# Two direct groups between the two batches of layer 0, and weights at another offset

## The chip, the cores and the metric

One core of one Trainium2 chip. The metric is the device time of one execution in microseconds, as the median of several.

## The reference

All arithmetic is float32. `x` is 2 x 1024 x 256. Layer 0 is a dense layer whose weights are picked by category; layer 1 is one picked expert and two shared experts (256 to 1024, relu, back to 256), mixed by a softmax gate that is computed from the first token.

```python
# layer 0
x = x + einsum('bsd,bdh->bsh', x, W[cat_ids]) + b[cat_ids][:, None]
# layer 1
s0 = relu(x @ swi[0]) @ swo[0];  s1 = relu(x @ swi[1]) @ swo[1]
eo = relu(x @ wi[type_label]) @ wo[type_label]          # one expert per batch
gate_in = concatenate([eo[:, 0], s0[:, 0], s1[:, 0]], -1)
w = softmax(relu(gate_in @ g1) @ g2)
x = x + eo * w[:, 0] + s0 * w[:, 1] + s1 * w[:, 2]
```

## The kernel before

Every operand of a matmul is split into a high half (rounded to float32r) and a low half (the rest), and each product is three matmuls: high by high, high by low, low by high. Tokens come in four tiles of 512 (two per batch), and the experts run as 6 passes of 4 groups (24 groups, `j`), each pass over a pair of tiles. Groups 0 and 1 ("direct") form their four hidden tiles from plain products over tiles of batch 0; later groups use Strassen-Winograd sums of weights (`s1` to `s4`) and of tokens (`t`). ScalarE makes the high halves of weights and the relu, VectorE the low halves of hidden tiles, GpSimd the weight sums and the low halves of weights. TensorE's program fixes the order of the beginning: warm-up, layer 0 of batches 0 and 1, direct group 0, direct group 1 with group 0's outputs in between, then group 2. Group `j`'s outputs are interleaved with group `j + 1`'s products.

Of the kernel before, what the change touches and what calls it, by code (L numbers as in the profile page):

```python
# [18 lines left out]
WARMUP = 18  # L19
# [4 lines left out]
RAW_A21, RAW_WO, RAW_A11, RAW_A12, RAW_A22, RAW_S = 0, 128, 640, 768, 896, 1024  # L24
# [11 lines left out]
N = len(PASSES) * GROUPS  # L36

# [6 lines left out]
def build(nc, x_t, cat_w, cat_b, mlp_w, mlp_ids, cat_ids, g1, g2, out_t):  # L44
# [8 lines left out]
    with ExitStack() as ctx:  # L53
# [31 lines left out]
        mix = sb("mix", [P, B, 3])  # L85


        with ExitStack() as early:
            x_hi = sb("x_hi", [P, B, HALVES, DC, TOK], F32R, early)
            x_lo = sb("x_lo", [P, B, HALVES, DC, TOK], F32R, early)  # L90
            w_raw = sb("w_raw", [P, B, DC * D], F32, early)
            w_hi = sb("w_hi", [P, B, DC * D], F32R, early)
            w_lo = sb("w_lo", [P, B, DC * D], F32R, early)
        y = sb("y", [P, KEPT, 2, DC * TOK])
        h_hi = sb("h_hi", [P, 2, 4, TOK], F32R)
        h_lo = sb("h_lo", [P, 2, 4, TOK], F32R)
# [10 lines left out]
        w_loaded = [sem(f"w_loaded{b}") for b in range(B)]  # L107
        bias_loaded = sem("bias_loaded")
        staged_loaded = [sem(f"staged_loaded{i}") for i in range(2)]
        g_loaded = sem("g_loaded")  # L110
# [56 lines left out]
        def load_x(eng, b):  # L167
            for t in range(HALVES):
                for d in range(DC):
                    eng.dma_start(x1_part(b, t, d), x_t[b][:, d, t * TOK:(t + 1) * TOK]).then_inc(x_loaded[b][t][d], 16)  # L170

        def load_group(eng, bank, j):
            eng.dma_start(staged[:, j % 2, 0:RAW_S],
                          mlp_w[bank, j % GROUPS:j % GROUPS + 1].rearrange("a k p n -> p (a k n)")
                          ).then_inc(staged_loaded[j % 2], 16)
# [16 lines left out]
        def _(sp):  # L192
            def load_layer0(b):
                cat = sp.value_load(cat_ids[0:1, b:b + 1], min_val=0, max_val=CATS - 1)
                sp.dma_start(w_raw[:, b, :], cat_w[bass.ds(cat, 1)].rearrange("a p d n -> p (a d n)")).then_inc(w_loaded[b], 16)
                sp.dma_start(bias[:, b, :], cat_b[bass.ds(cat, 1)].rearrange("a p d -> p (a d)")).then_inc(bias_loaded, 16)

            load_layer0(0)
            load_x(sp, 1)
            load_layer0(1)  # L200
            for q, (kind, _) in enumerate(PASSES):
# [11 lines left out]
                if q == 0:  # L213
                    sp.dma_start(g1_sb[:], g1).then_inc(g_loaded, 16)
                    sp.dma_start(g2_sb[:], g2).then_inc(g_loaded, 16)
# [11 lines left out]
        def _(pool):  # L227
            def subtract(out, a, b):
                return nc.gpsimd.tensor_tensor(out, a, b, ALU.subtract)  # L229

            def split_group(j):
                raw = staged[:, j % 2, :]
                pool.wait_ge(staged_loaded[j % 2], 16 * (j // 2 + 1))
                a21, a11, a12, a22 = (raw[:, at:at + P] for at in (RAW_A21, RAW_A11, RAW_A12, RAW_A22))
                s1, s2, s3, s4 = (raw[:, RAW_S + i * P:RAW_S + (i + 1) * P] for i in range(4))
                if j >= DIRECT:
                    n = before(j, 4)
                    nc.gpsimd.tensor_tensor(s1, a21, a22, ALU.add).then_inc(sums_ready, 1)  # L238
                    subtract(s3, a11, a21).then_inc(sums_ready, 1)
                    pool.wait_ge(sums_ready, n + 1)  # L240
                    subtract(s2, s1, a11).then_inc(sums_ready, 1)
                    pool.wait_ge(sums_ready, n + 3)
                    subtract(s4, a12, s2).then_inc(sums_ready, 1)
                pool.wait_ge(m_hi_ready, 2 * j + 1)
                subtract(m_lo[:, j % SLOTS, 0:PLAIN], raw[:, RAW_WO:RAW_S], m_hi[:, j % SLOTS, 0:PLAIN].bitcast(F32)).then_inc(m_split, 1)
                pool.wait_ge(m_hi_ready, 2 * j + 2)
                if j >= DIRECT:
                    subtract(m_lo[:, j % SLOTS, S1:SPLIT], raw[:, RAW_S:RAW], m_hi[:, j % SLOTS, S1:SPLIT].bitcast(F32)).then_inc(m_split, 1)
                else:
                    subtract(m_lo[:, j % SLOTS, A21:A21 + P], a21, m_hi[:, j % SLOTS, A21:A21 + P].bitcast(F32)).then_inc(m_split, 1)  # L250
# [19 lines left out]
            for t in range(HALVES):  # L270
                for d in range(DC):
                    pool.wait_ge(x_hi_ready[1], t * DC + d + 1)
                    subtract(x_part(x_lo, 1, t, d), x1_part(1, t, d), x_part(x_hi, 1, t, d).bitcast(F32)).then_inc(x_split[1][t], 1)
# [6 lines left out]
            for j in range(2, N):  # L280
# [9 lines left out]
        def _(act):  # L290
            def split_hi(j):
# [4 lines left out]
                nc.scalar.copy(m_hi[:, j % SLOTS, 0:PLAIN], staged[:, j % 2, RAW_WO:RAW_S]).then_inc(m_hi_ready, 1)  # L296

            def split_hi_sums(j):
                if j >= DIRECT:
                    act.wait_ge(sums_ready, before(j + 1, 4))  # L300
                    nc.scalar.copy(m_hi[:, j % SLOTS, S1:SPLIT], staged[:, j % 2, RAW_S:RAW]).then_inc(m_hi_ready, 1)
                else:
                    nc.scalar.copy(m_hi[:, j % SLOTS, A21:A21 + P], staged[:, j % 2, RAW_A21:RAW_A21 + P]).then_inc(m_hi_ready, 1)
# [13 lines left out]
            def hidden_hi(j, i):  # L317
# [3 lines left out]
                if j < DIRECT:  # L321
                    act.wait_ge(direct_done, 4 * j + NTH[i])
# [13 lines left out]
            load_x(act, 0)  # L336
            mlp = act.value_load(mlp_ids[0:1, 0:1], min_val=0, max_val=EXPERTS - 1)  # L337
            for j in range(2):
                load_group(act, bass.ds(mlp, 1), j)
            for d in range(DC):  # L340
                act.wait_ge(x_loaded[0][1][d], 16)
                nc.scalar.copy(x_part(x_hi, 0, 1, d), x1_part(0, 1, d)).then_inc(x_hi_ready[0], 1)
            act.wait_ge(w_loaded[0], 16)
            nc.scalar.copy(w_hi[:, 0, :], w_raw[:, 0, :]).then_inc(w_hi_ready, 1)
            for t in range(HALVES):
                for d in range(DC):
                    act.wait_ge(x_loaded[1][t][d], 16)
                    nc.scalar.copy(x_part(x_hi, 1, t, d), x1_part(1, t, d)).then_inc(x_hi_ready[1], 1)
                part_hi_of(t)
            act.wait_ge(w_loaded[1], 16)  # L350
            nc.scalar.copy(w_hi[:, 1, :], w_raw[:, 1, :]).then_inc(w_hi_ready, 1)
            split_hi(0)
            split_hi_sums(0)
            act.wait_ge(x1_ready, 3)
            nc.scalar.copy(t_hi[:, 1, 0, :], x1_part(0, 1, 0)).then_inc(b12_hi_ready, 1)
            part_hi_of(2)

            for j in range(N):
                if j < DIRECT:
                    for i in ORDER:  # L360
                        hidden_hi(j, i)
                    split_hi(j + 1)
                    split_hi_sums(j + 1)
                else:
                    keep(j, 0)
                    if j + 1 < N:
                        split_hi(j + 1)
                    keep(j, 1)
                    hidden_hi(j, 0)
                    if j + 1 < N:  # L370
                        split_hi_sums(j + 1)
                    keep(j, 2)
                    hidden_hi(j, 2)
                    hidden_hi(j, 1)
                    hidden_hi(j, 3)
# [5 lines left out]
                if j == 1:  # L381
                    for n in range(4):
                        t_hi_of(0, n)
# [15 lines left out]
        def _(dve):  # L399
# [12 lines left out]
            def hidden_lo(j, i):  # L412
                dve.wait_ge(h_hi_ready, 4 * j + NTH[i])
# [76 lines left out]

            nc.vector.memset(ones[:], 1.0).then_inc(ones_ready, 1)
# [5 lines left out]
            dve.wait_ge(w_hi_ready, 1)  # L497
            subtract(w_lo[:, 0, :], w_raw[:, 0, :], w_hi[:, 0, :].bitcast(F32)).then_inc(w_split[0], 1)
            for d in range(DC):
                dve.wait_ge(x_hi_ready[0], d + 1)  # L500
                subtract(x_part(x_lo, 0, 1, d), x1_part(0, 1, d), x_part(x_hi, 0, 1, d).bitcast(F32)).then_inc(x_split[0][1], 1)
            dve.wait_ge(bias_loaded, 32)
# [9 lines left out]
            for t in range(HALVES):  # L512
# [281 lines left out]
```

## Time and profile before

| | before |
|---|---|
| median of 3 runs | 295.66 us (294.31 to 297.38) |
| the profiled execution's own time | 293.68 us |
| its span | 291.7 us |
| TensorE matmul busy | 275.2 us (94%) |
| VectorE busy | 162.2 us (56%) |
| ScalarE busy | 147.9 us (51%) |
| GpSimd busy | 165.2 us (57%) |
| chain of waits, largest shares | PE 82%, POOL 8% |

The times are of whole executions; the span and everything in the profile are of one profiled execution, from its first to its last instruction. In the profile PE is the matmul side of TensorE and PEld its weight loads, which overlap; DVE is VectorE, ACT ScalarE, POOL GpSimd, SP SyncE; a small q behind a name is the engine's queue of DMA issues and other instructions that are not counted as busy. Matmuls are pipelined, so the start of one to the start of the next is the step, and a matmul's own time is longer than that.

### The profile page before, as it was taken

The page shows a single profiled execution, that of the slowest core. Times are in us where ns is not written, and L with a number is a line of the kernel's source. Part 1 is how long each engine was busy: PE and PEld are TensorE (multiplying, and loading weights), DVE is VectorE, ACT ScalarE, POOL GpSimd, SP SyncE. Part 2 cuts the span into 40 slices and gives each one's busy share as a digit, 9 for nine tenths or more (in the row PEclk, how much of TensorE's full clock was granted, in tenths as well). Part 3 has the DMA queues.
Part 4 walks back from the last instruction along what each step waited for, and adds up shares of the span by engine and source line. Part 5 has one row for each costly group of instructions (what it writes and reads, how often), then busy time and mean ns, then how long its engine had stood idle before and what let it go on. Part 6 is the DMA issues. An engine that isn't in the chain of part 4 may idle for free.

```text
span 291.7 us, 3470 instructions
## 1 busy us (share of the span) xinstructions
PE 275.2 (94%) x1180; PEld 222.1 (76%) x1180; DVE 162.2 (56%) x234; ACT 147.9 (51%) x254; POOL 165.2 (57%) x173
## 2 busy tenths in 40 slices
PE   8489497999999999999999999999999999999994
PEld 8357375777888888888888888888888888888883
DVE  3388313796366435555534566553664557875773
ACT  0560316576665664556665565454655456546320
POOL 0265393999997874992794473375256156344000
PEclk9889979999999999999999999999999999999999
DMA  6802040221022102102202120210220120200007
GB/s 198 305 0 74 0 180 0 72 75 52 22 72 74 70 2 72 72 3 72 72 2 72 72 70 4 72 72 1 75 72 21 51 74 0 72 0 2 1 3 286
DMA packets 6609, 18.31 MB, mean 63 GB/s; under 512 B 1088, under 2 KB 1088, under 8 KB 6592
## 3 DMA queue, kind: packets, MB, share of 16 engines
q1 hardware_dynamic: 5728, 16.00, 15.5%
q10 hardware_dynamic: 864, 2.10, 2.1%
q8 instruction: 9, 0.15, 0.2%
q14 instruction: 8, 0.07, 0.1%
HBM read 16.00 MB, written 2.10 MB: 62 GB/s over the span
## 4 chain that ended last, share of the span: by engine, by line
PE 82%; POOL 8%; ACTq 3%; ACT 3%; issue 2%; DVE 1%; POOLq 0%
PE acc L579 42%; PE chain L579 21%; PE right L579 11%; PE left L579 6%; POOL m_lo L229 3%; POOL t_raw L229 2%; ACTq L337 2%; PE acc L596 2%; POOL staged L229 1%; PE corner L579 1%; POOL x_lo L229 1%; ACTq L170 1%; POOL staged L238 1%; ACT m_hi L296 1%; DVE x_lo L401 1%
## 5 line engine op out<-in xcount | busy, mean ns | idle before, releaser
L229 POOL TENSOR_TENSOR m_lo<-staged,m_hi 128x896 fp32r<-128x896 f32 (+2 forms) x48 | 82.2, 1722 | 82.5 <-ACT m_hi L296 80.8
L579 PE MATMUL acc<-h_hi,m_hi 128*128 128x512 f32 x192 | 76.1, 396 | 0.0
L579 PE MATMUL acc<-h_hi,m_lo 128*128 128x512 f32 x192 | 75.8, 395 | 0.0
L579 PE MATMUL acc<-h_lo,m_hi 128*128 128x512 f32 x192 | 75.6, 394 | 0.0
L315 ACT COPY kept<-chain 128x512 f32<-128x512 f32 x66 | 38.8, 587 | 54.4 <-PE chain L579 54.4
L579 PEld LDWEIGHTS acc<-h_hi,m_lo 128*128 128x128 f32 x192 | 36.3, 189 | 8.6
L579 PEld LDWEIGHTS acc<-h_lo,m_hi 128*128 128x128 f32 x192 | 36.2, 189 | 8.4
L579 PEld LDWEIGHTS acc<-h_hi,m_hi 128*128 128x128 f32 x192 | 36.2, 189 | 7.7
L414 DVE SCALAR_TENSOR_TENSOR h_lo<-left,h_hi 128x512 fp32r<-128x512 f32 x24 | 16.6, 692 | 36.8 <-ACT h_hi L327 36.8
L229 POOL TENSOR_TENSOR staged<-staged 128x128 f32<-128x128 f32 x66 | 30.5, 477 | 1.7
L419 DVE TENSOR_TENSOR left<-left,kept 128x512 f32<-128x512 f32 x22 | 15.3, 697 | 26.6 <-PE left L579 26.6
L414 DVE SCALAR_TENSOR_TENSOR h_lo<-corner,h_hi 128x512 fp32r<-128x512 f32 x24 | 16.6, 692 | 18.6 <-ACT h_hi L327 18.6
L579 PE MATMUL chain<-t_hi,m_hi 128*128 128x512 f32 x66 | 26.7, 405 | 0.2 <-ACT kept L315 0.2
L419 DVE TENSOR_TENSOR corner<-right,kept 128x512 f32<-128x512 f32 x22 | 15.4, 700 | 20.1 <-ACT kept L315 20.1
L579 PE MATMUL chain<-t_hi,m_lo 128*128 128x512 f32 x66 | 26.1, 396 | 0.0
L579 PE MATMUL chain<-t_lo,m_hi 128*128 128x512 f32 x66 | 25.8, 392 | 0.0
L327 ACT ACTIVATE h_hi<-corner 128x512 fp32r<-128x512 f32 x24 | 14.4, 599 | 22.6 <-DVE corner L419 19.7
L327 ACT ACTIVATE h_hi<-right 128x512 fp32r<-128x512 f32 x24 | 14.4, 598 | 22.1 <-DVE right L419 19.1
L296 ACT CAST m_hi<-staged 128x896 fp32r<-128x896 f32 x24 | 22.6, 943 | 0.0
L327 ACT ACTIVATE h_hi<-left 128x512 fp32r<-128x512 f32 x24 | 14.4, 602 | 13.6 <-PE left L579 11.4
L414 DVE SCALAR_TENSOR_TENSOR h_lo<-right,h_hi 128x512 fp32r<-128x512 f32 x24 | 16.6, 692 | 5.6 <-ACT h_hi L327 2.7
L414 DVE SCALAR_TENSOR_TENSOR h_lo<-chain,h_hi 128x512 fp32r<-128x512 f32 x24 | 16.4, 682 | 2.8 <-ACT h_hi L327 2.8
(95 smaller groups left out, 445.0 us busy)
## 6 DMA issues: line engine op xcount, KB each, us to landing
staged<-mlp_w SPq DMA_DIRECT2D x22, 512.0 KB, 3.2
x<-x_t ACTq DMA_DIRECT2D x4, 256.0 KB, 4.4
x<-x_t SPq DMA_DIRECT2D x4, 256.0 KB, 5.5
staged<-mlp_w ACTq DMA_DIRECT2D x2, 512.0 KB, 5.0
out_t<-x SPq DMA_DIRECT2D x2, 512.0 KB, 3.3
out_t<-x SPq DMA_DIRECT2D x4, 256.0 KB, 2.9
g_sb<-g SPq DMA_DIRECT2D x1, 768.0 KB, 4.6
w_raw<-cat_w SPq DMA_DIRECT2D x2, 256.0 KB, 6.0
```

The source lines that it names most:

```text
L170: eng.dma_start(x1_part(b, t, d), x_t[b][:, d, t * TOK:(t + 1) * TOK]).then_inc(x_loaded[b][t][d], 16)
L229: return nc.gpsimd.tensor_tensor(out, a, b, ALU.subtract)
L238: nc.gpsimd.tensor_tensor(s1, a21, a22, ALU.add).then_inc(sums_ready, 1)
L296: nc.scalar.copy(m_hi[:, j % SLOTS, 0:PLAIN], staged[:, j % 2, RAW_WO:RAW_S]).then_inc(m_hi_ready, 1)
L315: nc.scalar.copy(kept[:, n, :], chain[:]).then_inc(kept_ready, 1)
L327: nc.scalar.activation(h_hi[:, j % 2, i, :], hidden[i][:], ACT.Relu).then_inc(h_hi_ready, 1)
L337: mlp = act.value_load(mlp_ids[0:1, 0:1], min_val=0, max_val=EXPERTS - 1)
L401: return nc.vector.tensor_tensor(out, a, b, ALU.subtract)
L414: nc.vector.scalar_tensor_tensor(out=h_lo[:, j % 2, i, :], in0=hidden[i][:], scalar=0.0, in1=h_hi[:, j % 2, i, :].bitcast(F32), op0=ALU.ma ...
L419: nc.vector.tensor_tensor(out[:], product[:], kept[:, n, :], ALU.add).then_inc(hidden_ready, 1)
L579: last = nc.tensor.matmul(out[:], half[:, slot, at:at + P], moving, start=(start and n == 0), stop=(stop and n == 2), skip_group_check=True)
L596: last = nc.tensor.matmul(acc[t][d][:], w[:, b, at:at + P], x_part(x, b, t, i), start=(n == 0), stop=(n == len(passes) - 1))
```

## The change

The order of the beginning on all engines becomes: layer 0 of batch 0, the products of direct groups 0 and 1, layer 0 of batch 1, the outputs of group 0, group 2. Loads of layer-0 weights come in two halves with a semaphore each, the direct groups' weights in two loads (input blocks first, output blocks second), all expert weights and batch 1 now on SyncE's queue; ScalarE runs a one-column relu between its two pairs of token loads. Work on the low halves of layer 0 moves in part from GpSimd to VectorE. In SBUF a 256-byte tensor stands ahead of the split weights, and other tensors are reordered and padded, so that weights begin 256 bytes off the activations modulo 512. The diff, cut to its core:

```diff
-WARMUP = 18
+WARMUP = 16
+PAD = 104
         staged = sb("staged", [P, 2, RAW])
+        sb("shift", [P, 64])
         m_hi = sb("m_hi", [P, SLOTS, SPLIT], F32R)
         m_lo = sb("m_lo", [P, SLOTS, SPLIT], F32R)
+        with ExitStack() as early:
+            w_raw = sb("w_raw", [P, B, DC * D], F32, early)
+            w_hi = sb("w_hi", [P, B, DC * D], F32R, early)
+            w_lo = sb("w_lo", [P, B, DC * D], F32R, early)
         kept = sb("kept", [P, 3, TOK])
...
+        table = sb("table", [P, 1])
+        sb("fill", [P, PAD])
+        h_hi = sb("h_hi", [P, 2, 4, TOK], F32R)
+        h_lo = sb("h_lo", [P, 2, 4, TOK], F32R)
         with ExitStack() as early:
             x_hi = sb("x_hi", [P, B, HALVES, DC, TOK], F32R, early)
             x_lo = sb("x_lo", [P, B, HALVES, DC, TOK], F32R, early)
-            w_raw, w_hi, w_lo ...
         y = sb("y", [P, KEPT, 2, DC * TOK])
-        h_hi, h_lo ...
...
         def load_group(eng, bank, j):
+            if j < DIRECT:
+                eng.dma_start(staged[:, j % 2, A11:RAW_S], group_weights(bank, j, slice(A11, RAW_S))).then_inc(staged_loaded[j % 2], 16)
+                eng.dma_start(staged[:, j % 2, WO:A11], group_weights(bank, j, slice(WO, A11))).then_inc(wo_loaded[j], 16)
+            else:
+                eng.dma_start(staged[:, j % 2, 0:RAW_S], group_weights(bank, j, slice(0, RAW_S))).then_inc(staged_loaded[j % 2], 16)
...
             load_layer0(0)                      # SyncE
-            load_x(sp, 1)
-            load_layer0(1)
...
-                    if j < 2:
-                        continue
-                    sp.wait_ge(m_split, 2 * (j - 1))
+                    if j >= 2:
+                        sp.wait_ge(m_split, second_part(j - 2))
                     load_group(sp, bank, j)
+                    if j == 1:
+                        for t in range(HALVES):
+                            load_x(sp, 1, t)
+                        load_layer0(1)
...
-            for t in range(HALVES):             # GpSimd
-                for d in range(DC):
-                    pool.wait_ge(x_hi_ready[1], t * DC + d + 1)
-                    subtract(x_part(x_lo, 1, t, d), ...)
-            pool.wait_ge(w_hi_ready, 2)
-            subtract(w_lo[:, 1, :], w_raw[:, 1, :], w_hi[:, 1, :].bitcast(F32)).then_inc(w_split[1], 1)
-            split_group(0)
-            split_group(1)
+            split_first(0, False)
+            split_first(1, False)
+            for d in range(DC):
+                pool.wait_ge(x_hi_ready[1], d + 1)
+                subtract(x_part(x_lo, 1, 0, d), ...)
+            split_first(0, True)
+            split_first(1, True)
             pool.wait_ge(x1_ready, 4)
             pair_sums(0)
...
-            load_x(act, 0)                      # ScalarE
-            mlp = act.value_load(mlp_ids[0:1, 0:1], min_val=0, max_val=EXPERTS - 1)
-            for j in range(2):
-                load_group(act, bass.ds(mlp, 1), j)
-            x_hi of batch 0 (second half), w_hi 0, x_hi of batch 1, part_hi 0 and 1, w_hi 1, split_hi(0) ...
+            load_x(act, 0, 0)
+            act.wait_ge(ones_ready, 1)
+            nc.scalar.activation(table[:], ones[:, 0:1], ACT.Relu)
+            load_x(act, 0, 1)
+            for d in range(DC):
+                w_hi_of(0, d)
+            for d in range(DC):
+                x_hi_of(0, 1, d)
+            split_first_hi(0, False)
+            part_hi_of(0)
+            part_hi_of(1)
...
-            for b in range(B):                  # TensorE
-                for t in range(HALVES):
-                    for d in range(DC):
-                        layer0(b, t, d)
-            for j in range(N):
-                if j < DIRECT:
-                    direct(j, 0)
-                    output(j - 1, 0)
...
+            layer0_of(0)
+            for j in range(DIRECT):
+                for i in range(4):
+                    direct(j, i)
+            layer0_of(1)
+            for u in range(8):
+                output(0, u)
+            for j in range(DIRECT, N):
```

## Rows read from the trace of the kernel before

**Rows 1.** The timeline, TensorE at the beginning: start us, us, engine, line, work, [idle before].

```profile
1.06 6.61 PE L701 MATMUL left<-ones 128*128 128x128 f32 x36 [1.06 <-DVE ones L491]
...
11.99 0.50 PE L596 MATMUL acc<-x_hi,w_hi 128*128 128x512 f32 x1 [4.32 <-ACT w_hi L344]
...
22.26 0.73 PE L596 MATMUL acc<-x_hi,w_lo 128*128 128x512 f32 x2 [1.53 <-POOL w_lo L229]
...
36.27 0.50 PE L579 MATMUL left<-part_hi,m_hi 128*128 128x512 f32 x1 [3.73 <-POOL m_lo L229]
...
50.79 0.50 PE L579 MATMUL chain<-part_hi,m_hi 128*128 128x512 f32 x1 [1.61 <-POOL m_lo L229]
```

**Rows 2.** Three windows: PE, PEld, DVE, ACT, POOL busy us, granted clock, DMA share, GB/s.

```profile
12.00:18.00 6.00, 6.00 (x19) 4.78 (x20) 5.97 (x6) 2.22 (x5) 3.00 (x3) 0.72 0.22 81
...
36.00:42.00 6.00, 5.73 (x18) 4.58 (x19) 0.69 (x1) 1.01 (x2) 5.92 (x7) 0.72 0.57 217
...
58.00:284.00 226.00, 225.76 (x979) 182.79 (x979) 129.13 (x195) 125.96 (x217) 135.93 (x145) 1.00 0.13 45
```

More of the change, by code:

```diff
@@ L18 @@
 DIRECT = 2
-WARMUP = 18
+WARMUP = 16
 SLOTS = 3
-RAW_A21, RAW_WO, RAW_A11, RAW_A12, RAW_A22, RAW_S = 0, 128, 640, 768, 896, 1024
+RAW_A21, RAW_S = 896, 1024
 RAW = RAW_S + 4 * P
@@ L106, in build @@
         x_loaded = [[[sem(f"x_loaded{b}{t}{d}") for d in range(DC)] for t in range(HALVES)] for b in range(B)]
-        w_loaded = [sem(f"w_loaded{b}") for b in range(B)]
-        bias_loaded = sem("bias_loaded")
+        w_loaded = [[sem(f"w_loaded{b}{d}") for d in range(DC)] for b in range(B)]
+        bias_loaded = [sem(f"bias_loaded{b}") for b in range(B)]
         staged_loaded = [sem(f"staged_loaded{i}") for i in range(2)]
+        wo_loaded = [sem(f"wo_loaded{i}") for i in range(DIRECT)]
         g_loaded = sem("g_loaded")
@@ L165, in part_no, with load_x, group_weights, nth @@
             return PARTS.index((*tile, d))
-        def load_x(eng, b):
-            for t in range(HALVES):
-                for d in range(DC):
-                    eng.dma_start(x1_part(b, t, d), x_t[b][:, d, t * TOK:(t + 1) * TOK]).then_inc(x_loaded[b][t][d], 16)
-        def load_group(eng, bank, j):
-            eng.dma_start(staged[:, j % 2, 0:RAW_S],
-                          mlp_w[bank, j % GROUPS:j % GROUPS + 1].rearrange("a k p n -> p (a k n)")
-                          ).then_inc(staged_loaded[j % 2], 16)
+        def load_x(eng, b, t):
+            for d in range(DC):
+                eng.dma_start(x1_part(b, t, d), x_t[b][:, d, t * TOK:(t + 1) * TOK]).then_inc(x_loaded[b][t][d], 16)
+        def group_weights(bank, j, columns):
+            return mlp_w[bank, j % GROUPS:j % GROUPS + 1, :, columns].rearrange("a k p n -> p (a k n)")
+        def load_group(eng, bank, j):
+            if j < DIRECT:
[3 more added lines that the diff above has]
+                eng.dma_start(staged[:, j % 2, 0:RAW_S], group_weights(bank, j, slice(0, RAW_S))).then_inc(staged_loaded[j % 2], 16)
+        def nth(j, i):
+            return i + 1 if j < DIRECT else NTH[i]
+        def first_part(j):
+            return j + 1 if j < DIRECT else 2 * j + 1
+        def second_part(j):
+            return DIRECT + j + 1 if j < DIRECT else 2 * j + 2
         def before(j, each):
@@ L229, in subtract, with split_first @@
                 return nc.gpsimd.tensor_tensor(out, a, b, ALU.subtract)
+            def split_first(j, second):
+                at, to = (WO, A11) if second else (A11, RAW_S)
+                pool.wait_ge(m_hi_ready, second_part(j) if second else first_part(j))
+                subtract(m_lo[:, j % SLOTS, at:to], staged[:, j % 2, at:to], m_hi[:, j % SLOTS, at:to].bitcast(F32)).then_inc(m_split, 1)
             def split_group(j):
@@ L233, in split_group @@
                 pool.wait_ge(staged_loaded[j % 2], 16 * (j // 2 + 1))
-                a21, a11, a12, a22 = (raw[:, at:at + P] for at in (RAW_A21, RAW_A11, RAW_A12, RAW_A22))
+                a11, a12, a22, a21 = (raw[:, at:at + P] for at in (A11, A12, A22, RAW_A21))
                 s1, s2, s3, s4 = (raw[:, RAW_S + i * P:RAW_S + (i + 1) * P] for i in range(4))
[L236 to L250, printed above, removed]
+                n = before(j, 4)
+                nc.gpsimd.tensor_tensor(s1, a21, a22, ALU.add).then_inc(sums_ready, 1)
+                subtract(s3, a11, a21).then_inc(sums_ready, 1)
+                pool.wait_ge(sums_ready, n + 1)
+                subtract(s2, s1, a11).then_inc(sums_ready, 1)
+                pool.wait_ge(sums_ready, n + 3)
+                subtract(s4, a12, s2).then_inc(sums_ready, 1)
+                pool.wait_ge(m_hi_ready, first_part(j))
+                subtract(m_lo[:, j % SLOTS, 0:PLAIN], raw[:, 0:PLAIN], m_hi[:, j % SLOTS, 0:PLAIN].bitcast(F32)).then_inc(m_split, 1)
+                pool.wait_ge(m_hi_ready, second_part(j))
+                subtract(m_lo[:, j % SLOTS, S1:SPLIT], raw[:, RAW_S:RAW], m_hi[:, j % SLOTS, S1:SPLIT].bitcast(F32)).then_inc(m_split, 1)
             def pair_sums(pair):
@@ L268, in split_sums @@
                     subtract(t_lo[:, pair % 2, i, :], t_raw[:, i, :], t_hi[:, pair % 2, i, :].bitcast(F32)).then_inc(t_split, 1)
-            for t in range(HALVES):
-                for d in range(DC):
-                    pool.wait_ge(x_hi_ready[1], t * DC + d + 1)
-                    subtract(x_part(x_lo, 1, t, d), x1_part(1, t, d), x_part(x_hi, 1, t, d).bitcast(F32)).then_inc(x_split[1][t], 1)
-            pool.wait_ge(w_hi_ready, 2)
-            subtract(w_lo[:, 1, :], w_raw[:, 1, :], w_hi[:, 1, :].bitcast(F32)).then_inc(w_split[1], 1)
-            split_group(0)
-            split_group(1)
+            split_first(0, False)
+            split_first(1, False)
+            for d in range(DC):
+                pool.wait_ge(x_hi_ready[1], d + 1)
+                subtract(x_part(x_lo, 1, 0, d), x1_part(1, 0, d), x_part(x_hi, 1, 0, d).bitcast(F32)).then_inc(x_split[1][0], 1)
+            split_first(0, True)
+            split_first(1, True)
             pool.wait_ge(x1_ready, 4)
             pair_sums(0)
-            for j in range(2, N):
+            for j in range(DIRECT, N):
                 split_group(j)
@@ L290, in _, with split_first_hi @@
         def _(act):
+            def split_first_hi(j, second):
+                at, to = (WO, A11) if second else (A11, RAW_S)
+                if second:
+                    act.wait_ge(wo_loaded[j], 16)
+                else:
+                    act.wait_ge(staged_loaded[j % 2], 16)
+                nc.scalar.copy(m_hi[:, j % SLOTS, at:to], staged[:, j % 2, at:to]).then_inc(m_hi_ready, 1)
             def split_hi(j):
@@ L295, in split_hi, with x_hi_of, w_hi_of @@
                 act.wait_ge(staged_loaded[j % 2], 16 * (j // 2 + 1))
-                nc.scalar.copy(m_hi[:, j % SLOTS, 0:PLAIN], staged[:, j % 2, RAW_WO:RAW_S]).then_inc(m_hi_ready, 1)
+                nc.scalar.copy(m_hi[:, j % SLOTS, 0:PLAIN], staged[:, j % 2, 0:PLAIN]).then_inc(m_hi_ready, 1)
             def split_hi_sums(j):
[L299 to L303, printed above, removed]
+                act.wait_ge(sums_ready, before(j + 1, 4))
+                nc.scalar.copy(m_hi[:, j % SLOTS, S1:SPLIT], staged[:, j % 2, RAW_S:RAW]).then_inc(m_hi_ready, 1)
+            def x_hi_of(b, t, d):
+                act.wait_ge(x_loaded[b][t][d], 16)
+                nc.scalar.copy(x_part(x_hi, b, t, d), x1_part(b, t, d)).then_inc(x_hi_ready[b], 1)
+            def w_hi_of(b, d):
+                act.wait_ge(w_loaded[b][d], 16)
+                nc.scalar.copy(w_hi[:, b, d * D:(d + 1) * D], w_raw[:, b, d * D:(d + 1) * D]).then_inc(w_hi_ready, 1)
             def part_hi_of(n):
@@ L321, in hidden_hi @@
                 if j < DIRECT:
-                    act.wait_ge(direct_done, 4 * j + NTH[i])
+                    act.wait_ge(direct_done, 4 * j + i + 1)
                 elif i == 1:
@@ L334, in t_hi_of @@
                 nc.scalar.copy(t_hi[:, pair % 2, i, :], t_raw[:, i, :]).then_inc(t_hi_ready, 1)
-            load_x(act, 0)
-            mlp = act.value_load(mlp_ids[0:1, 0:1], min_val=0, max_val=EXPERTS - 1)
-            for j in range(2):
-                load_group(act, bass.ds(mlp, 1), j)
+            load_x(act, 0, 0)
+            act.wait_ge(ones_ready, 1)
+            nc.scalar.activation(table[:], ones[:, 0:1], ACT.Relu)
+            load_x(act, 0, 1)
             for d in range(DC):
[L341 to L353, printed above, removed]
+                w_hi_of(0, d)
+            for d in range(DC):
+                x_hi_of(0, 1, d)
+            split_first_hi(0, False)
+            part_hi_of(0)
+            part_hi_of(1)
             act.wait_ge(x1_ready, 3)
@@ L356, in _ @@
             part_hi_of(2)
-            for j in range(N):
-                if j < DIRECT:
-                    for i in ORDER:
-                        hidden_hi(j, i)
+            split_first_hi(1, False)
+            hidden_hi(0, 0)
+            x_hi_of(1, 0, 0)
+            hidden_hi(0, 1)
+            x_hi_of(1, 0, 1)
+            hidden_hi(0, 2)
+            split_first_hi(0, True)
+            hidden_hi(0, 3)
+            for d in range(DC):
+                w_hi_of(1, d)
+            split_first_hi(1, True)
+            for d in range(DC):
+                x_hi_of(1, 1, d)
+            for i in range(4):
+                hidden_hi(1, i)
+            for n in range(4):
+                t_hi_of(0, n)
+            split_hi(DIRECT)
+            split_hi_sums(DIRECT)
+            for j in range(DIRECT, N):
+                keep(j, 0)
+                if j + 1 < N:
                     split_hi(j + 1)
+                keep(j, 1)
+                hidden_hi(j, 0)
+                if j + 1 < N:
                     split_hi_sums(j + 1)
[L364 to L375, printed above, removed]
+                keep(j, 2)
+                hidden_hi(j, 2)
+                hidden_hi(j, 1)
+                hidden_hi(j, 3)
                 q = j // GROUPS - 1
@@ L380, in _ @@
                         nc.scalar.copy(y_part(q, 0, d), acc[0][d][:]).then_inc(y_first, 1)
-                if j == 1:
-                    for n in range(4):
-                        t_hi_of(0, n)
                 if j == 2:
@@ L412, in hidden_lo @@
             def hidden_lo(j, i):
[L413 removed]
+                dve.wait_ge(h_hi_ready, 4 * j + nth(j, i))
                 nc.vector.scalar_tensor_tensor(out=h_lo[:, j % 2, i, :], in0=hidden[i][:], scalar=0.0,
@@ L489, in add_acc, with w_lo_of, x_lo_of @@
                                                ).then_inc(last_added if kind == 2 else added[b][t], 1)
+            def w_lo_of(b, d):
+                dve.wait_ge(w_hi_ready, b * DC + d + 1)
+                at = slice(d * D, (d + 1) * D)
+                subtract(w_lo[:, b, at], w_raw[:, b, at], w_hi[:, b, at].bitcast(F32)).then_inc(w_split[b], 1)
+            def x_lo_of(b, t, d):
+                dve.wait_ge(x_hi_ready[b], b * t * DC + d + 1)
+                subtract(x_part(x_lo, b, t, d), x1_part(b, t, d), x_part(x_hi, b, t, d).bitcast(F32)).then_inc(x_split[b][t], 1)
             nc.vector.memset(ones[:], 1.0).then_inc(ones_ready, 1)
@@ L496, in _ @@
                 subtract(x_part(x_lo, 0, 0, d), x1_part(0, 0, d), x_part(x_hi, 0, 0, d).bitcast(F32)).then_inc(x_split[0][0], 1)
-            dve.wait_ge(w_hi_ready, 1)
-            subtract(w_lo[:, 0, :], w_raw[:, 0, :], w_hi[:, 0, :].bitcast(F32)).then_inc(w_split[0], 1)
             for d in range(DC):
-                dve.wait_ge(x_hi_ready[0], d + 1)
-                subtract(x_part(x_lo, 0, 1, d), x1_part(0, 1, d), x_part(x_hi, 0, 1, d).bitcast(F32)).then_inc(x_split[0][1], 1)
-            dve.wait_ge(bias_loaded, 32)
+                w_lo_of(0, d)
+            for d in range(DC):
+                x_lo_of(0, 1, d)
+            dve.wait_ge(bias_loaded[0], 16)
             make_x1(0, 0, 0)
@@ L511, in _ @@
             part_lo_of(2)
-            for t in range(HALVES):
-                for d in range(DC):
-                    make_x1(1, t, d)
-            for j in range(N):
-                q = (j - 1) // GROUPS - 1
-                if j < DIRECT:
-                    for i in ORDER:
-                        hidden_lo(j, i)
-                else:
-                    dve.wait_ge(left_done, before(j, 1) + 1)
-                    dve.wait_ge(kept_ready, before(j, 3) + 1)
-                    add_kept(left, left, 0)
-                    if j % GROUPS == 1 and q >= 0:
-                        for d in range(DC):
-                            if q < KEPT:
-                                dve.wait_ge(outputs_done, acc_done(q, 1, d))
-                                nc.vector.tensor_copy(y_part(q, 1, d), acc[1][d][:]).then_inc(y_second, 1)
-                            else:
-                                add_acc(q, 1, d)
-                    hidden_lo(j, 0)
-                    dve.wait_ge(right_done, before(j, 2) + 1)
-                    dve.wait_ge(kept_ready, before(j, 3) + 3)
-                    add_kept(corner, right, 2)
-                    hidden_lo(j, 2)
-                    if j == KEPT * GROUPS + GROUPS:
-                        add_acc(KEPT, 0, 0)
-                    dve.wait_ge(right_done, before(j, 2) + 2)
-                    add_kept(right, right, 1)
-                    hidden_lo(j, 1)
-                    if j == KEPT * GROUPS + GROUPS:
-                        add_acc(KEPT, 0, 1)
-                    hidden_lo(j, 3)
-                if j == 1:
-                    for i in range(4):
-                        dve.wait_ge(t_hi_ready, i + 1)
-                        subtract(t_lo[:, 0, i, :], t_raw[:, i, :], t_hi[:, 0, i, :].bitcast(F32)).then_inc(t_split, 1)
@@ new lines, in _ @@
+            for i in range(4):
+                hidden_lo(0, i)
+            for d in range(DC):
+                w_lo_of(1, d)
+            for d in range(DC):
+                x_lo_of(1, 1, d)
+            dve.wait_ge(bias_loaded[1], 16)
+            make_x1(1, 0, 0)
+            for i in range(4):
+                hidden_lo(1, i)
+            make_x1(1, 0, 1)
+            make_x1(1, 1, 0)
+            make_x1(1, 1, 1)
+            for i in range(4):
+                dve.wait_ge(t_hi_ready, i + 1)
+                subtract(t_lo[:, 0, i, :], t_raw[:, i, :], t_hi[:, 0, i, :].bitcast(F32)).then_inc(t_split, 1)
@@ new lines, in _ @@
+            for j in range(DIRECT, N):
+                q = (j - 1) // GROUPS - 1
+                dve.wait_ge(left_done, before(j, 1) + 1)
+                dve.wait_ge(kept_ready, before(j, 3) + 1)
+                add_kept(left, left, 0)
+                if j % GROUPS == 1 and q >= 0:
+                    for d in range(DC):
+                        if q < KEPT:
+                            dve.wait_ge(outputs_done, acc_done(q, 1, d))
+                            nc.vector.tensor_copy(y_part(q, 1, d), acc[1][d][:]).then_inc(y_second, 1)
+                        else:
+                            add_acc(q, 1, d)
+                hidden_lo(j, 0)
+                dve.wait_ge(right_done, before(j, 2) + 1)
+                dve.wait_ge(kept_ready, before(j, 3) + 3)
+                add_kept(corner, right, 2)
+                hidden_lo(j, 2)
+                if j == KEPT * GROUPS + GROUPS:
+                    add_acc(KEPT, 0, 0)
+                dve.wait_ge(right_done, before(j, 2) + 2)
+                add_kept(right, right, 1)
+                hidden_lo(j, 1)
+                if j == KEPT * GROUPS + GROUPS:
+                    add_acc(KEPT, 0, 1)
+                hidden_lo(j, 3)
@@ L583, in layer0 @@
             def layer0(b, t, d):
-                passes = [(w_hi, x, i) for i in range(DC) for x in (x_hi, x_lo)] + [(w_lo, x_hi, i) for i in range(DC)]
-                for n, (w, x, i) in enumerate(passes):
-                    if t == d == n == 0:
-                        pe.wait_ge(w_hi_ready, b + 1)
-                    if d == 0 and w is w_hi and x is x_hi:
-                        pe.wait_ge(x_split[b][t], i + 1)
-                    if t == d == 0 and n == 2 * DC:
-                        pe.wait_ge(w_split[b], 1)
-                    if b and n == 0:
-                        pe.wait_ge(x1_ready, t * DC + d + 1)
-                    at = i * D + d * P
-                    last = nc.tensor.matmul(acc[t][d][:], w[:, b, at:at + P], x_part(x, b, t, i),
-                                            start=(n == 0), stop=(n == len(passes) - 1))
+                for i in range(DC):
+                    at = i * D + d * P
+                    for n, (w, x) in enumerate(((w_hi, x_hi), (w_hi, x_lo), (w_lo, x_hi))):
+                        if t == d == n == 0:
+                            pe.wait_ge(w_hi_ready, b * DC + i + 1)
+                        if d == n == 0:
+                            pe.wait_ge(x_split[b][t], i + 1)
+                        if t == d == 0 and n == 2:
+                            pe.wait_ge(w_split[b], i + 1)
+                        if b and i == n == 0:
+                            pe.wait_ge(x1_ready, t * DC + d + 1)
+                        last = nc.tensor.matmul(acc[t][d][:], w[:, b, at:at + P], x_part(x, b, t, i),
+                                                start=(i == n == 0), stop=(i == DC - 1 and n == 2))
                 last.then_inc(layer0_done, 1)
@@ L606, in direct @@
             def direct(j, i):
-                alpha, beta = PAIRS[0]
                 slot = j % SLOTS
                 if i == 0:
-                    pe.wait_ge(m_split, 2 * j + 1)
-                    if j == 0:
-                        pe.wait_ge(part_split, 2)
-                if i == 2:
-                    pe.wait_ge(m_split, 2 * j + 2)
-                    if j == 0:
-                        pe.wait_ge(part_split, 3)
-                        pe.wait_ge(b12_split, 1)
+                    pe.wait_ge(m_split, first_part(j))
+                if j == i == 0:
+                    pe.wait_ge(part_split, 2)
+                if j == 0 and i == 2:
+                    pe.wait_ge(b12_split, 1)
+                    pe.wait_ge(part_split, 3)
                 if j:
-                    pe.wait_ge(h_split, 4 * (j - 1) + NTH[i])
+                    pe.wait_ge(h_split, 4 * (j - 1) + nth(j - 1, i))
                 blocks = (A11, A12) if i in (0, 3) else (A21, A22)
@@ L636, in product @@
                 if n == 1:
-                    pe.wait_ge(m_split, 2 * j + 1)
-                    pe.wait_ge(h_split, 4 * (j - 1) + NTH[1])
+                    pe.wait_ge(m_split, first_part(j))
+                    pe.wait_ge(h_split, 4 * (j - 1) + nth(j - 1, 1))
                     if new_pair:
@@ L654, in product @@
                         pe.wait_ge(t_split, 4 * pair + 2)
-                    pe.wait_ge(m_split, 2 * j + 2)
+                    pe.wait_ge(m_split, second_part(j))
                     pe.wait_ge(kept_ready, before(j, 3) + 1)
@@ L684, in output @@
                 if d == 0:
-                    pe.wait_ge(h_split, 4 * j + NTH[i])
+                    pe.wait_ge(h_split, 4 * j + nth(j, i))
+                if u == 0 and j < DIRECT:
+                    pe.wait_ge(m_split, second_part(j))
                 if first:
@@ L701, in _, with layer0_of @@
                 nc.tensor.matmul(left[:, 0:P], ones[:], ones[:], start=True, stop=True)
-            for b in range(B):
+            def layer0_of(b):
                 for t in range(HALVES):
@@ L705, in _ @@
                         layer0(b, t, d)
-            for j in range(N):
-                if j < DIRECT:
-                    direct(j, 0)
-                    output(j - 1, 0)
-                    direct(j, 2)
-                    output(j - 1, 1)
-                    output(j - 1, 2)
-                    direct(j, 1)
-                    output(j - 1, 3)
-                    output(j - 1, 4)
-                    direct(j, 3)
-                    output(j - 1, 5)
-                    output(j - 1, 6)
-                    output(j - 1, 7)
-                    continue
+            layer0_of(0)
+            for j in range(DIRECT):
+                for i in range(4):
+                    direct(j, i)
+            layer0_of(1)
+            for u in range(8):
+                output(0, u)
+            for j in range(DIRECT, N):
                 product(j, 1)
```

17 lines of the change are left out of this document (6 added, 11 removed).

## The prediction

> TensorE bounds this kernel. From 58 to 284 us it is busy for 225.8 of 226 us at full clock [rows 2], so ahead of that stretch only TensorE's idle time and its time at reduced clock can be won.
>
> Up to the first Strassen product at 50.79 us the rows show that time. TensorE waits 4.32 us after its warm-up for the first layer-0 weights, then 1.53 us for the low half of batch 1's weights, 3.73 us for group 1's low weights and 1.61 us for group 2's [rows 1]. The granted clock is 0.72 in 12 to 18 us and in 36 to 42 us [rows 2], each behind one of the longer waits, which costs about 0.28 x 6 = 1.7 us a time.
>
> The change takes the ScalarE table load and the expert-index load out of the way of the first weight cast, splits weights into halves that are usable earlier, and drops two of 18 warm-up matmuls (6.61 / 18 x 2 = 0.7 us). So layer 0 can begin near 7 us instead of 11.99. The two direct groups follow layer 0 of batch 0 at once; their operands need only batch 0. Layer 0 of batch 1 and group 0's outputs then fill the time in which GpSimd splits group 2. No TensorE work is added.
>
> The sum: start 4.3 + 0.7 = 5.0, later waits 1.5 + 3.7 + 1.6 = 6.8, clock 3.4; together 15.2 us. I keep back 2 us for new short waits, since expert weights are now issued third on SyncE's queue and may land just after layer 0 of batch 0 ends. The shifted addresses touch every matmul; the busy stretch takes 226 / 979 = 0.231 us per recorded matmul [rows 2], and I count 1 us of gain for it.
>
> The strongest way to the other side: the new offset makes weight and activation reads collide, and 20 ns on each of some 1,010 later matmuls costs 20 us, so that the kernel ends at 301 us.
>
> I predict 281.5 us, range 278 to 287. Chances: faster by over 1% 0.93, within 1% 0.04, slower 0.03.

## The result and the profile after

| | before | after |
|---|---|---|
| median of 10 runs | 294.14 us (292.40 to 297.38) | 271.77 us (271.34 to 272.06) |
| ratio | | 0.9239, 95% interval 0.9209 to 0.9269 |
| span of the profiled execution | 291.7 us | 270.1 us |
| first layer-0 matmul | 11.99 us | 7.70 us |
| first matmul of group 2 | 50.79 us | 35.06 us |

The change takes 22.4 us off. The predicted time was 281.5 us with a range from 278 to 287, so the direction was right, the size was too small, and the measured time lies below the range. The page of the kernel after, engines and clock (the 40 slices show busy time and granted clock in tenths):

```profile
PE 264.5 (98%) x1176; PEld 219.3 (81%) x1176; DVE 160.2 (59%) x239; ACT 148.3 (55%) x257; POOL 160.8 (60%) x170
...
PE   8899999999999999999999999999999999999994
...
PEclk9999999999999999999999999999999999999999
...
PE 96%; DMA 2%; SPq 1%; DVE 0%; ACT 0%; issue 0%
```

The last line is the chain that ended last, by engine: it is TensorE itself for 96% of the span, where it was 82% before, and GpSimd's 8% is gone. The list of TensorE's waits in the kernel after (engine, line, waited for: us in total, times, longest us) has two entries left. The first is the start of the warm-up; the four weight waits of [rows 1] have become one of 0.9 us:

```profile
PE left L759 <- DVE ones L548: 1.1, 1, 1.1
PE acc L657 <- ACT w_hi L347: 0.9, 1, 0.9
```

The timeline of the kernel after shows the opening that answers to [rows 1]: layer 0 of batch 0, the first direct product, the first output of group 0 and group 2 follow one another, and only the first two rows have a wait.

```profile
1.06 5.72 PE L759 MATMUL left<-ones 128*128 128x128 f32 x32 [1.06 <-DVE ones L548]
...
7.70 0.50 PE L657 MATMUL acc<-x_hi,w_hi 128*128 128x512 f32 x1 [0.92 <-ACT w_hi L347]
...
13.30 0.39 PE L640 MATMUL left<-part_hi,m_hi 128*128 128x512 f32 x1
...
29.62 0.39 PE L640 MATMUL acc<-h_hi,m_hi 128*128 128x512 f32 x1
...
35.06 0.39 PE L640 MATMUL chain<-part_hi,m_hi 128*128 128x512 f32 x1
```

Windows of the kernel after, in the columns of [rows 2]: the granted clock stays at 1.00 where it had been 0.72, and 977 matmuls are recorded in 220 us of the long stretch, where 979 had taken 226.

```profile
6.00:12.00 6.00, 5.08 (x26) 4.06 (x26) 4.31 (x8) 3.44 (x7) 1.29 (x1) 1.00 0.84 259
12.00:18.00 6.00, 6.00 (x28) 4.99 (x27) 4.92 (x8) 4.39 (x9) 2.49 (x2) 1.00 0.54 182
...
42.00:262.00 220.00, 220.00 (x977) 182.05 (x976) 126.18 (x195) 125.47 (x217) 133.90 (x144) 1.00 0.14 46
```

So there are two gains, one ahead of group 2 and one behind it. The second is read best from a whole group, from the first matmul of one group to that of the next, 45 matmuls of 512 columns. Before (first fence) a group takes 156.11 - 145.69 = 10.42 us (10.41 in most groups of the stretch), after (second fence) 157.63 - 147.43 = 10.20 us, with TensorE busy all the time in both:

```profile
145.69 0.40 PE L579 MATMUL chain<-part_hi,m_hi 128*128 128x512 f32 x1
...
156.11 0.40 PE L579 MATMUL chain<-part_hi,m_hi 128*128 128x512 f32 x1
```

```profile
147.43 0.39 PE L640 MATMUL chain<-part_hi,m_hi 128*128 128x512 f32 x1
...
157.63 0.39 PE L640 MATMUL chain<-part_hi,m_hi 128*128 128x512 f32 x1
```

The spans split as follows, by the starts of matmuls in the two timelines:

| stretch | before | after | difference |
|---|---|---|---|
| up to the first layer-0 matmul | 11.99 | 7.70 | -4.29 |
| from there to group 2 | 38.80 | 27.36 | -11.44 |
| groups 2 and 3 | 22.02 | 20.57 | -1.45 |
| group 4 to the end of the last matmul | 215.05 | 210.82 | -4.23 |
| behind it | 3.80 | 3.65 | -0.15 |

The first two rows are the opening, 15.73 us together. The fourth is the shorter step; groups 2 and 3 have a little of both.

### The profile page after: what moved, and what is told of

The parts are those of the page before. It is cut to its first block, busy times and chain, and to the rows that moved or that the text cites. A ratio compares the mean times of both kernels' runs of the same rounds, so it can differ in the third digit from the quotient of the medians.

```text
span 270.1 us, 3474 instructions
## 1 busy us (share of the span) xinstructions
PE 264.5 (98%) x1176; PEld 219.3 (81%) x1176; DVE 160.2 (59%) x239; ACT 148.3 (55%) x257; POOL 160.8 (60%) x170
## 4 chain that ended last, share of the span: by engine, by line
PE 96%; DMA 2%; SPq 1%; DVE 0%; ACT 0%; issue 0%
PE acc L640 48%; PE chain L640 23%; PE right L640 12%; PE left L640 7%; PE acc L657 4%; DMA w_raw<-cat_w 2%; PE corner L640 1%; SPq L219 1%; PE left L788 0%; DVE x L535 0%; ACT w_hi L347 0%; PE left L794 0%; SPq L221 0%
## 5 line engine op out<-in xcount | busy, mean ns | idle before, releaser
L259 POOL TENSOR_TENSOR m_lo<-staged,m_hi 128x512 fp32r<-128x512 f32 (+1 forms) x48 | 81.5, 1706 | 80.7 <-ACT m_hi L335 65.7
L640 PE MATMUL acc<-h_hi,m_lo 128*128 128x512 f32 x192 | 74.7, 389 | 0.0
L640 PE MATMUL acc<-h_lo,m_hi 128*128 128x512 f32 x192 | 74.7, 389 | 0.0
L640 PE MATMUL acc<-h_hi,m_hi 128*128 128x512 f32 x192 | 74.7, 389 | 0.0
L640 PE MATMUL chain<-t_hi,m_hi 128*128 128x512 f32 x66 | 25.9, 393 | 0.0
L335 ACT CAST m_hi<-staged 128x896 fp32r<-128x896 f32 x22 | 20.8, 943 | 0.0
L259 POOL TENSOR_TENSOR t_lo<-t_raw,t_hi 128x512 fp32r<-128x512 f32 x12 | 15.3, 1296 | 2.5 <-ACT t_hi L378 2.5
```

The lines of the kernel that those rows point to most:

```text
L640: last = nc.tensor.matmul(out[:], half[:, slot, at:at + P], moving, start=(start and n == 0), stop=(stop and n == 2), skip_group_check=True)
```

## Experiments

The question is what shortened the step in the long stretch: the new offsets in SBUF (theory A) or the new order, which leaves no long wait and no clock drop ahead of it (theory B).

### The order alone

Changed kernel; the experts' weights, token tiles and hidden tiles (what the relu leaves and the output matmuls stream) stand at the old distances from one another. Only layer 0 differs from both kernels: its tokens start 320 bytes above its weights modulo 512, where the old kernel has 0 and the changed one 256.

```diff
-        sb("shift", [P, 64])
-PAD = 104
+PAD = 120
```

> The changed order with the old offsets: the 256-byte tensor ahead of the weights is gone and the padding is sized so that weights stand again at the offset (modulo 512) of the token tiles, and the hidden tiles 320 bytes off them. Theory A, the offset between weights and activations sets the step of the matmuls in the long stretch: a group takes 10.41 us again where the changed kernel has 10.20, so some 22 groups cost 4.5 us more and the time is about 276.3 us (275.3 to 277.5); the opening stays as in the changed kernel, group 2 beginning near 35.1 us. Theory B, the step comes from the order (no long TensorE waits and no clock drop before it): a group takes 10.20 us and the time is 271.8 us.

Measured: 276.72 us (276.43 to 277.53), ratio 0.9416 (0.9368 to 0.9464). Group 2 begins at 35.08 us, so the opening keeps its whole gain; a group takes 149.68 - 139.26 = 10.42 us in this kernel's timeline:

```profile
139.26 0.40 PE L639 MATMUL chain<-part_hi,m_hi 128*128 128x512 f32 x1
...
149.68 0.40 PE L639 MATMUL chain<-part_hi,m_hi 128*128 128x512 f32 x1
```

Theory B falls: with the new order in place the step is the old one.

### The offsets alone

Kernel before, with the tensors placed as in the changed one (tensors that only move are named in short):

```diff
+        sb("shift", [P, 64])
         m_hi = sb("m_hi", [P, SLOTS, SPLIT], F32R)
...
+            w_raw, w_hi, w_lo            # here, under kept and g1_sb
...
+        sb("table", [P, 1])
+        sb("fill", [P, 104])
+        h_hi, h_lo                       # here, ahead of x_hi
```

> The old order with the new offsets (weights 256 bytes off all activations modulo 512). Theory A: groups take 10.20 us instead of 10.41, the opening keeps its waits and group 2 begins near 50.5 us; the time falls by about 4.5 us to 289.6 us (288.5 to 290.5). Theory B: groups take 10.41 us and the time stays at 294.1 us.

Measured: 288.78 us (286.62 to 290.36), ratio 0.9818 (0.9742 to 0.9893), so the gain lies between about 3 and 8 us, with the predicted 4.5 in it. The four executions differ in their clock: the one of 286.62 us had a mean granted clock of 1.00, the others 0.975 to 0.988. The four waits of [rows 1] are all still there at the same lengths (4.3, 1.5, 3.7 and 1.6 us), and a group takes 153.20 - 143.00 = 10.20 us:

```profile
143.00 0.39 PE L583 MATMUL chain<-part_hi,m_hi 128*128 128x512 f32 x1
...
153.20 0.39 PE L583 MATMUL chain<-part_hi,m_hi 128*128 128x512 f32 x1
```

The two halves add up: 293.94 - 276.72 = 17.2 us for the order and 293.94 - 288.78 = 5.2 us for the offsets, together 22.4 us, which is what the whole change measured. How close the sum comes is in part luck, as the second term is only known to 2 us or so; the two groups of 10.42 and 10.20 us are the firmer evidence.

### Weights and activations at one offset

Changed kernel; all three kinds of tensors start at the same offset modulo 512:

```diff
-        sb("shift", [P, 64])
-PAD = 104
+PAD = 168
```

> The changed order with weights, token tiles and hidden tiles all at one offset modulo 512. Theory A in its form that equal offsets are what costs: a group takes 10.4 to 10.5 us, time 276 to 278 us, at least as slow as with the old offsets. Its rival A2, that it was the hidden tiles standing off the token tiles: a group takes 10.20 us and the time is 271.8 us. Theory B: 271.8 us too.

Measured: 271.64 us (271.32 to 272.0), a group 157.74 - 147.54 = 10.20 us:

```profile
147.54 0.39 PE L639 MATMUL chain<-part_hi,m_hi 128*128 128x512 f32 x1
...
157.74 0.39 PE L639 MATMUL chain<-part_hi,m_hi 128*128 128x512 f32 x1
```

Equal offsets cost nothing, so the 256 bytes between weights and activations are not what helped. What is left is that the hidden tiles had stood 320 bytes above the weights and the token tiles.

### Weights 320 bytes off all activations

Two readings remain: the distance of 320 bytes between weights and what streams against them (theory D), or hidden tiles at another offset than token tiles (theory T).

```diff
-        sb("shift", [P, 64])
-PAD = 104
+        sb("shift", [P, 80])
+PAD = 88
```

> The changed kernel with all activations at one offset modulo 512, as it has them, and the weights 320 bytes off instead of 256. Theory D, what costs is a distance of 320 bytes between weights and the activations that they meet, while 0 and 256 are cheap: a group takes 10.4 us or more, time 276 us or more. Theory T, what costs is that hidden tiles stand at another offset than token tiles, so that successive matmuls stream from different offsets: here they do not, a group takes 10.20 us and the time is 271.7 us.

Measured: 279.19 us (278.86 to 280.43), ratio 0.9537 (0.9486 to 0.9589). A group takes 151.06 - 140.56 = 10.50 us, the longest of all:

```profile
140.56 0.39 PE L640 MATMUL chain<-part_hi,m_hi 128*128 128x512 f32 x1
...
151.06 0.40 PE L640 MATMUL chain<-part_hi,m_hi 128*128 128x512 f32 x1
```

### Hidden tiles 256 bytes off weights and token tiles

```diff
-        sb("shift", [P, 64])
```

> The changed kernel without the 256-byte tensor ahead of the weights, padding as it was: weights at the offset of the token tiles, hidden tiles 256 bytes off both. Theory D: all distances between weights and activations are 0 or 256, so a group takes 10.20 us and the time is 271.7 us. Theory T: hidden tiles stand off the token tiles, so a group takes about 10.4 us and the time is 276 us.

Measured: 271.95 us (271.5 to 272.02), a group 157.78 - 147.58 = 10.20 us:

```profile
147.58 0.39 PE L639 MATMUL chain<-part_hi,m_hi 128*128 128x512 f32 x1
...
157.78 0.39 PE L639 MATMUL chain<-part_hi,m_hi 128*128 128x512 f32 x1
```

Both runs go theory D's way and against theory T.

One more reading fits all of these runs: every slow placement has a tensor that starts 320 bytes off the others (the hidden tiles before, the weights in the run before this one), and its own start could be what is slow, whatever it meets. The kernel before speaks against that. Its layer 0 has weights and tokens that both start there, 320 bytes above the experts' weights, at distance 0 from each other, and behind its waits six steps take 26.47 - 25.11 = 1.36 us, 0.227 us each, the short step:

```profile
25.11 0.61 PE L596 MATMUL acc<-x_hi,w_lo 128*128 128x512 f32 x2
...
26.47 0.61 PE L596 MATMUL acc<-x_hi,w_lo 128*128 128x512 f32 x2
```

### The start made late again

Changed kernel; ScalarE loads the expert index and the direct groups' weights, and has no early relu:

```diff
-                    load_group(sp, bank, j)
+                    if j >= DIRECT:
+                        load_group(sp, bank, j)
...
             load_x(act, 0, 0)
-            act.wait_ge(ones_ready, 1)
-            nc.scalar.activation(table[:], ones[:, 0:1], ACT.Relu)
             load_x(act, 0, 1)
+            mlp = act.value_load(mlp_ids[0:1, 0:1], min_val=0, max_val=EXPERTS - 1)
+            for j in range(DIRECT):
+                load_group(act, bass.ds(mlp, 1), j)
```

> The changed kernel with the expert index and the direct groups' weights loaded on ScalarE's queue again and without the early relu, so that ScalarE's first cast comes late as before. If the early start and the clock that it keeps are terms of their own: layer 0 begins near 11.7 us instead of 7.70, the granted clock drops for some us behind the wait, and the time rises by 4.0 + 1.7 = 5.7 us to 277.5 us (276 to 279). Rival, that slack behind the start absorbs it: the time rises by less than 3 us.

Measured: 275.91 us (275.55 to 276.34), 4.1 us above the changed kernel; expected were 5.7, and the time lies just below the expected range. Its timeline: the table load stands ahead of the first cast again, and layer 0 begins at 10.10 us instead of 7.70, less late than expected, since here the cast of the weights comes ahead of that of the tokens and the index load is shorter (3.3 us on ScalarE's queue where the old kernel had 5.0).

```profile
8.35 1.28 ACT L348 ACT_TABLE_LOAD   x1 [8.35 <-issue]
9.65 0.71 ACT L348 CAST w_hi<-w_raw 128x256 fp32r<-128x256 f32 x2
...
10.10 0.79 PE L659 MATMUL acc<-x_hi,w_hi 128*128 128x512 f32 x1 [2.81 <-ACT w_hi L348]
```

And in its windows the clock behind that wait of 2.81 us:

```profile
10.00:16.00 6.00, 5.90 (x20) 4.76 (x21) 4.24 (x8) 3.16 (x7) 1.35 (x1) 0.76 0.83 297
16.00:22.00 6.00, 6.00 (x29) 4.95 (x28) 4.81 (x8) 4.49 (x9) 2.79 (x3) 1.00 0.08 20
```

Group 2 begins at 38.77 us against 35.06: 3.71 us later, of which 2.40 are the later start and the other 1.31 the reduced clock ((1 - 0.76) x 6 = 1.4 us by the window). The span ends 3.7 us later as well. So nothing behind the start absorbs it: in this kernel a microsecond lost there is lost at the end.

## Why the prediction was too small

The main cause of the measured 22.4 us is the opening. TensorE's first layer-0 matmul comes 4.29 us earlier, and from there to group 2 it needs 27.36 us instead of 38.80, because it no longer waits and its clock no longer drops: 15.7 us together. Run alone, with the old offsets, the new order took 276.72 us against 293.94, a gain of 17.2 us. The rest, 5 us, comes from the addresses, that is, from where weights and streamed tiles start in SBUF: the changed kernel with the old offsets put back took 276.72 us instead of 271.77, and the old kernel with the new offsets alone 288.78 us instead of 293.94.

The step that failed is the term for the shifted addresses: 1 us of gain was counted, without a reading behind it, and they gave 5. The measured time lies 9.7 us below the forecast. Of that, 4 us are this term, 2 us a reserve for new waits that did not come, 1.5 us the base (the forecast set out from 295.66 us, the median of 3 runs; that of 10 is 294.14), 1 us the small waits that two groups right behind the opening got rid of, and 0.5 us the opening; 0.7 us stay unassigned. The mechanism of the opening was right. For the addresses the forecast had none.

A group below is one of the 24 parts of the experts' work, in the steady stretch 45 matmuls of 512 columns. Hidden tiles are what the relu leaves; 24 of the 45, the output matmuls, stream them, and the other 21 stream token tiles or their sums. Point by point:

- *The start, predicted at 5.0 us* (layer 0 near 7 us instead of 11.99). Measured 4.29: it begins at 7.70, now 0.92 us behind the warm-up. The load of the weights ends the wait: they are issued at 2.65 us and the first cast begins at 7.24. The 0.7 us that were counted for two dropped warm-up matmuls gave nothing of their own, as TensorE still waits behind the shorter warm-up. With ScalarE's old loads put back and the early relu taken out, the start came 2.4 us later and the whole kernel 4.1 us, so that much of the term is shown; the other 1.9 us were not taken apart. The Trainium skill, "ScalarE: Activation LUTs", section "What ACT_TABLE_LOAD costs", gives about 1283 ns for the table load that the early relu moves out of the way; the traces agree, with 1.28 us.
- *The later waits, 6.8 us, and the reduced clock, 3.4 us.* Both are gone in full. The stretch from the first layer-0 matmul to group 2 became 11.44 us shorter, 1.2 us more than these two terms together. The whole opening measured 15.73 us, where the terms, without the reserve, added up to 15.2. The clock term is that of one profiled execution: over its executions the kernel before had a mean granted clock of 0.974 to 0.994, the changed one of 0.997 to 1.00.
- *A reserve of 2 us for new short waits.* None arose. The prediction feared that expert weights, issued third on SyncE's queue, would land after layer 0 of batch 0; GpSimd ended the first low half at 11.26 us (start 9.97, 1.29 long), and TensorE came for it at 13.30.
- *Groups 2 and 3*, the first two that use Strassen sums, of which the prediction did not speak, took 1.45 us less. Of that about 2 x 0.21 = 0.4 us are the shorter step, the other 1 us small waits of the old order in its first Strassen groups. One is the wait that stood in the old timeline at 68.40 us, 0.24 us for ScalarE's copy of the chain; with the new offsets in the old order the two groups still took 10.64 and 11.32 us, against 10.74 and 11.28 before.
- *The offsets, counted as 1 us of gain.* This is the step that failed most: they are worth 5 us. The prediction took the 0.231 us per matmul of the long stretch as the base and had no reading of what the addresses do to it. The steady group of 45 matmuls went from 10.41 to 10.20 us, a step (from the start of one matmul to that of the next) of 226.7 instead of 231.3 ns.
- *The way to the other side*: that the new offset makes reads collide, at 20 ns a matmul. It was the old placement that had the longer step. The dearest placement that was timed cost 6.6 ns a matmul.

The mechanism in the title of the change, weights 256 bytes off the activations, is not what pays. The old layout had the experts' weights at the same offset modulo 512 as the token tiles and the hidden tiles 320 bytes above them. Five placements were timed, two of them with either order (distances modulo 512; offsets worked out from the sizes of the tensors in their order, each start rounded up to 32 bytes):

| weights against token tiles | weights against hidden tiles | order | a group | median |
|---|---|---|---|---|
| 0 | 320, hidden tiles above | old | 10.41 us | 293.94 us |
| 256 | 256 | old | 10.20 us | 288.78 us |
| 0 | 320, hidden tiles above | new | 10.41 us | 276.72 us |
| 256 | 256 | new | 10.20 us | 271.77 us |
| 0 | 0 | new | 10.20 us | 271.64 us |
| 0 | 256 | new | 10.20 us | 271.95 us |
| 320, weights above | 320, weights above | new | 10.50 us | 279.19 us |

Distances of 0 and 256 bytes are equally good, and 320 is dear: with the weights 320 above everything that they meet, a group is 0.30 us longer, with the 24 output matmuls' hidden tiles 320 above the weights, 0.21. The two cases cannot be scaled into one another, for two reasons. The direction matters: in the kernel with the new order and the old distances, layer 0's tokens all stand 320 above its weights, and a step there takes 229 ns (25.23 to 27.98 us, twelve steps), not 233. And in the old placement all 45 matmuls of a group are slowed alike, about 231 ns for the output matmuls and 232 for the others, whose own distance is 0 (means of the steps between 60 and 260 us). It is not the start of a tensor by itself that is slow: the old kernel's layer 0 had weights and tokens that both started where the hidden tiles did, modulo 512, and there a step behind the waits took 227 ns. Modulo 512 is only a way of counting here: as 0 and 256 cost the same, the period may be 256 bytes as well.

So the part of the change that pays is the padding that moves the hidden tiles; the 256-byte tensor ahead of the weights does nothing by itself, as the kernel without it but with the same padding took 271.95 us. Other distances were not run.

The old trace held the sign of it. Its timeline has group 0, where no hidden tile streams yet, at a shorter step: first and last matmul of 24,

```profile
26.93 0.39 PE L579 MATMUL left<-part_hi,m_hi 128*128 128x512 f32 x1
...
32.15 0.39 PE L579 MATMUL right<-part_hi,m_lo 128*128 128x512 f32 x1
```

which makes (32.15 - 26.93) / 23 = 0.227 us a step at full clock, against 0.231 in the long stretch, where TensorE waits for nothing either. A matmul that takes longer with nothing in front of it was there to be asked about, and the prediction read only the mean.

The Trainium skill, "TensorE: Matmul & The Clock Gate", section "Step-by-step: what each phase is for", says that the weight load and the streaming operand have read ports of their own, so that loading the next weights takes no SBUF bandwidth from the running matmul. The runs here differ from that: with only addresses changed the step was 226.7 ns (10.20 / 45) at distances of 0 and 256 bytes and 233.3 ns (10.50 / 45) at 320. That a collision of the two reads makes the difference is the obvious reading, but only the dependence on the distance is shown, not the place where it arises.

## What to carry to other kernels

Where one engine sets the whole time, look at its step in several stretches, not at its busy share: two stretches of the same instruction at the same clock and with no wait, one 2% slower, are a question about addresses, and placing weights and streamed tensors 0 or 256 bytes from one another modulo 512 is a cheap thing to try (5 us of 294 here). Where the opening of a kernel is a chain of short preparations on other engines, fill TensorE's order with work whose operands are ready (here the products of two groups ahead of the second batch), and see that the first cast does not queue behind loads and table loads: 15.2 of the 15.7 us were there to be read from TensorE's waits and the clock rows behind them. A reserve for new waits should come from the slack of the particular operand, as a start and a duration in the trace give it, and not be a round number.

## What the runs showed of the hardware

- The step of a 128 x 512 matmul of float32r with its own weight load depends on where weights and streamed operand lie relative to each other: 226.7 ns at 0 or 256 bytes modulo 512, 233.3 ns with the weights 320 above the streamed operand, 229 ns with the streamed operand 320 above the weights, and in the mixed case, the latter for the output matmuls alone, 231.3 ns on average.
- In the mixed case the slower step is not confined to those matmuls: in group 1 of the old kernel, where outputs stand in between, products at distance 0 ran at 0.232 us (42.78 to 43.94 us, five steps), while the same products of group 0 ran at 0.227.
- Behind a wait the step is longer for some matmuls with good distances too: in the changed kernel the ten steps from 8.03 us on took 232 ns on average and the thirteen behind them 226.7. In the mixed case products and outputs take turns every few matmuls, so their long steps may be such beginnings over and over; no run shows that.
- In the profiled executions the granted clock fell to the lower of its levels, 1.2 GHz, for a time (0.72 to 0.76 on average over 6 us) at or just behind TensorE waits of 4.3, 3.7 and 2.8 us, and stayed at 2.4 GHz behind waits of 0.9, 1.5 and 1.6 us. It does not fall in every execution: one of four of the old order with the new offsets had a mean of 1.00.
